# Folding the per-tile sums on VectorE instead of GpSimd in a recommender tower

## The diff under test

The function that folds a tile is taken from GpSimd, and VectorE's own (once for the last tile alone) takes any tile. Tiles 0, 1 and 2 are folded by VectorE in groups 9, 17 and 25, in steps 4, 11, 12 and 14. The last tile's fold stays where it was.

```diff
-FOLD_AT, FOLD_GROUPS = {4: 0, 11: 1}, {22: 0, 24: 1, 26: 2}
+FOLD_AT = {4: 0, 11: 1, 12: 2, 14: 3}
 # gpsimd
-            def fold_tile(t, step):
-                s_t = (s1, s2)[step // 2]
-                out = (f1[:, t * P:(t + 1) * P], f2b[:, t, :])[step // 2]
-                if t or step:
-                    pool.wait_ge(mlp_fold, 4 * t + step)
-                if step == 0:
-                    pool.wait_ge(c1_free, GROUPS_TILE * (t + 1))
-                if step == 2:
-                    pool.wait_ge(final_steps, 2 * GROUPS_TILE * (t + 1))
-                if step % 2 == 0:
-                    nc.gpsimd.tensor_tensor(out=s_half[:, :], in0=s_t[:, t, 0:2 * P], in1=s_t[:, t, 2 * P:4 * P],
-                                            op=ALU.add).then_inc(mlp_fold, 1)
-                else:
-                    nc.gpsimd.tensor_tensor(out=out, in0=s_half[:, 0:P], in1=s_half[:, P:2 * P],
-                                            op=ALU.add).then_inc(mlp_fold, 1)
...
                     add_products(D_GROUP * g + c)
-                    if g in FOLD_GROUPS:
-                        fold_tile(FOLD_GROUPS[g], c)
 # vector
-            def fold_last_tile(step):
-                t = TILES - 1
+            def fold_tile(t, step):
                 s_t = (s1, s2)[step // 2]
                 out = (f1[:, t * P:(t + 1) * P], f2b[:, t, :])[step // 2]
-                dve.wait_ge(mlp_fold, 4 * t + step)
                 if step % 2 == 0:
                     if step:
                         dve.wait_ge(final_steps, 2 * GROUPS_TILE * (t + 1))
+                    if t or step:
+                        dve.wait_ge(mlp_fold, 4 * t + step)
                     nc.vector.tensor_tensor(out=s_half[:, :], in0=s_t[:, t, 0:2 * P], in1=s_t[:, t, 2 * P:4 * P],
                                             op=ALU.add).then_inc(mlp_fold, 1)
                 else:
+                    dve.wait_ge(mlp_fold, 4 * t + step)
                     nc.vector.tensor_tensor(out=out, in0=s_half[:, 0:P], in1=s_half[:, P:2 * P],
                                             op=ALU.add).then_inc(mlp_fold, 1)
...
                     if g >= 1 and s in FINISH_AT:
                         finish(g - 1, FINISH_AT[s])
-                    if g == GROUPS - 1 and s in FOLD_AT:
-                        fold_last_tile(FOLD_AT[s])
+                    if g > GROUPS_TILE and g % GROUPS_TILE == 1 and s in FOLD_AT:
+                        fold_tile(t - 1, FOLD_AT[s])
+                    if g == GROUPS - 1 and FOLD_AT.get(s, 2) < 2:
+                        fold_tile(TILES - 1, FOLD_AT[s])
...
             finish(GROUPS - 1, 0)
             finish(GROUPS - 1, 1)
-            fold_last_tile(2)
-            fold_last_tile(3)
+            fold_tile(TILES - 1, 2)
+            fold_tile(TILES - 1, 3)
```

## The computation

```python
e = jnp.stack([tbl_0[ids[:, 0]], ..., tbl_31[ids[:, 31]]], axis=1)     # 512 x 32 x 32
x0 = prev = e
for W in (filter_0, filter_1):                                         # 128 maps each
    z = jnp.einsum('bhd,bmd->bhmd', x0, prev)
    b, h, m, d = z.shape
    z = z.reshape(b, h * m, d)
    cur = jax.nn.relu(jnp.einsum('bpd,pn->bnd', z, W[0]))
    prev = cur
    outs.append(cur)
z = jnp.sum(jnp.concatenate(outs, axis=1), axis=-1)                    # sum over the 32 dimensions d
h = jnp.concatenate([z, dense_ctx], axis=1)
h = jnp.maximum(h @ W_top1 + b_top1, 0.0)
h = jnp.maximum(h @ W_top2 + b_top2, 0.0)
y = h @ W_top3
```

## The kernel as it stood

| | |
|---|---|
| time, median of 3 runs | 918.47 us (918.28 to 918.69) |
| profiled execution | 918.28 us, span 916.2 us |
| PE busy | 869.9 us (95%) |
| DVE busy | 746.0 us (81%) |
| ACT busy | 768.7 us (84%) |
| POOL busy | 743.5 us (81%) |
| chain that ended last | PE 94%, POOL 3%, ACT 1% |

### Its profile

The page is one execution under the profiler, slowest core; times in us unless marked ns, Lnnn a source line. Parts: engine busy times, 40 slices in busy tenths (PEclk is TensorE's granted clock), DMA queues, the critical chain, the costliest instruction groups (busy, mean ns, idle before and its releaser), DMA issues.

```text
span 916.2 us, 14313 instructions
## 1 busy us (share of the span) xinstructions
PE 869.9 (95%) x3869; PEld 708.1 (77%) x3869; DVE 746.0 (81%) x2361; ACT 768.7 (84%) x2459; POOL 743.5 (81%) x620
## 2 busy tenths in 40 slices
PE   1279999999999999999999999999999999999998
PEld 0158888888888888888888888888888888888874
DVE  3238888898888888888888888888888888888892
ACT  1379988999899889998998899989988999898862
POOL 6779888988888889888888898877877778777670
PEclk9999999999999999999999999999999999999999
DMA  6000000000000000000000000000000000000000
GB/s 181 14 11 3 4 3 4 4 4 3 4 3 4 3 3 4 4 3 4 2 4 3 4 4 4 3 3 1 2 1 0 1 1 1 1 1 1 1 1 0
DMA packets 9356, 6.93 MB, mean 8 GB/s; under 512 B 4267, under 2 KB 7947, under 8 KB 9276
## 3 DMA queue, kind: packets, MB, share of 16 engines
q0 software_dynamic: 4096, 2.11, 1.5%
q1 hardware_dynamic: 4021, 3.35, 1.4%
q10 hardware_dynamic: 1158, 0.57, 0.2%
HBM read 6.02 MB, written 0.00 MB: 7 GB/s over the span
## 4 chain that ended last, share of the span: by engine, by line
PE 94%; POOL 3%; ACT 1%; issue 1%; DMA 1%; DVE 0%
PE bank L336 26%; PE bank L340 25%; PE bank L337 25%; PE bank L316 3%; PE bank L327 3%; PE bank L328 3%; PE bank L330 3%; POOL sb_emb L213 3%; PE bank L308 1%; PE bank L406 1%; PE bank L322 1%; PE bank L442 1%; PE bank L397 1%; ACT sb_prod L561 1%; PE bank L398 0%
## 5 line engine op out<-in xcount | busy, mean ns | idle before, releaser
L561 ACT ACTIVATE sb_prod<-bank,sb_emb 128x128 f32<-128x128 f32 x2048 | 578.4, 378 | 81.6 <-PE bank L340 76.6
L756 DVE SCALAR_TENSOR_TENSOR sb_acc<-bank,sb_emb,sb_acc 128x128 f32<-128x128 f32 x1792 | 503.7, 344 | 53.0 <-PE bank L340 51.5
L336 PE MATMUL bank<-sb_w_hi,sb_c_hi 128*128 128x512 f32 x1024 | 403.2, 394 | 0.7 <-ACT sb_c_hi L543 0.7
L340 PE MATMUL bank<-sb_w_hi,sb_c_lo 128*128 128x512 f32 x1024 | 399.6, 390 | 0.0
L337 PE MATMUL bank<-sb_w_lo,sb_c_hi 128*128 128x512 f32 x1024 | 399.3, 390 | 0.0
L222 POOL TENSOR_TENSOR sb_gpair<-sb_prod 128x1024 f32<-128x1024 f32 x128 | 307.5, 2403 | 98.1 <-ACT sb_prod L561 97.8
L340 PEld LDWEIGHTS bank<-sb_w_hi,sb_c_lo 128*128 128x128 f32 x1024 | 192.2, 188 | 41.6 <-DVE sb_c_lo L693 0.4
L336 PEld LDWEIGHTS bank<-sb_w_hi,sb_c_hi 128*128 128x128 f32 x1024 | 192.5, 188 | 41.0 <-ACT sb_c_hi L543 1.0
L337 PEld LDWEIGHTS bank<-sb_w_lo,sb_c_hi 128*128 128x128 f32 x1024 | 192.7, 188 | 40.1
L225 POOL TENSOR_TENSOR sb_gsum<-sb_gpair 128x512 f32<-128x512 f32 x128 | 175.8, 1374 | 10.0
L213 POOL DMA_INDIRECT sb_emb<-tbl,sb_ids x128 | 122.8, 959 | 28.0 <-issue 15.5
(11 more groups left out here) (99 smaller groups left out, 398.3 us busy)
## 6 DMA issues: line engine op xcount, KB each, us to landing
sb_emb<-tbl,sb_ids POOLq DMA_INDIRECT x128, 2.4
sb_wt<-W_top SPq DMA_DIRECT2D x2, 512.0 KB
sb_w0m<-w_a ACTq DMA_DIRECT2D x1, 256.0 KB
sb_w0m_b<-w_b ACTq DMA_DIRECT2D x1, 256.0 KB
sb_wt_d<-W_top SPq DMA_DIRECT2D x1, 96.0 KB
sb_ids<-ids SPq DMA_DIRECT2D x1, 64.0 KB, 2.9
sb_dense<-dense_ctx SPq DMA_DIRECT2D x1, 32.0 KB
sb_w0t<-w_a ACTq DMA_DIRECT2D x1, 24.0 KB
```

Source lines behind the costliest of these rows:

```text
L336: nc.tensor.matmul(bank[:, :], hi, w1_hi[:, cols], start=True, stop=False)
L340: nc.tensor.matmul(bank[:, :], lo, w1_hi[:, cols], start=False, stop=True).then_inc(full, 1)
L561: last_product = nc.scalar.activation(prod[:, k % PROD_RING, cols], bank[:, cols], ACT.Copy, scale=emb[:, t, h, d0 + c:d0 + c + 1])
L756: nc.vector.scalar_tensor_tensor(out=so_far, in0=bank[:, j * MAPS:(j + 1) * MAPS], scalar=emb[:, t, h, d:d + 1], in1=before, op0=ALU.mult, ...
```

## Forecast, written ahead of the run

TensorE was taken to bound the kernel, with VectorE's spare time absorbing the moved folds. The sum was 918.5 + 0 - 0 = 918.5 us, 8 times in 10 between 917.9 and 919.6 us.

## Measured

Slower: a run takes 0.53% more time than it did.

The changed kernel takes 924.04 us (median of 6 runs, 923.68 to 924.38) against 918.99 us before (918.28 to 919.73): 1.0053 times the time, 95% interval 1.0043 to 1.0063, so 4 to 5.8 us slower. The profiled execution of it has a span of 922.4 us. Its start differs from the earlier one too: the first products begin 1.2 us later (57.12 us after the start against 55.91), ahead of anything that the change touches.

What follows compares the result with a forecast made beforehand.

Steps and rivals of the forecast that it cites:

- TensorE bounds the kernel: Where the change acts: TensorE busy for all 27.00 us of a steady stretch, VectorE 23.5 us, GpSimd 23.8 us.
- freeing GpSimd of 7.2 us: GpSimd loses four adds for each of three tiles, 2.4 us a tile; they filled waiting time, so the gain is nothing.
- the strongest way to the slower side: Stretched folds at steps 11, 12 and 14: TensorE waits 1 us in each of three groups, ending at 921.5 us.
- the size of a fold on VectorE: Four adds in groups 9, 17 and 25: 1.4 to 4.4 us a tile, 4 to 13 us over the kernel.
- the 1.45 us that one add of the last tile showed: A step in the last tile's group, in the busy stretch, already bears this length, and TensorE shows no pause there.
- TensorE's pauses put at 0: The three moved folds add 3 x 0 us to the end in the likeliest case.
- The spare 3.5 us a group: VectorE's room in a 27 us steady stretch, about one group of 16 steps, to take the folds.
- the three banks: Three result banks of buffer between TensorE and VectorE, set against folds of 1.4 to 4.4 us a tile.

## Looking back

### Why the prediction was wrong

**The main cause.** The kernel became slower (918.99 to 924.04 us) because two of the four adds that VectorE took over for each tile read both inputs from SBUF while GpSimd's large add (2.40 us, every fourth step) was running, and each was held until that add ended: 1.86 and 2.42 us instead of 0.28. This took 3.7 us more of VectorE's time (1.86 + 2.42 - 2 x 0.28) within four steps. TensorE twice found the bank that it was to fill next not yet read out by VectorE, and stood still; each of the three groups with a moved fold became 1.70 us longer, 5.1 us in all, and the interval of the measured difference is 4 to 5.8 us. With those two adds replaced by a reduction that reads one tensor, at the same steps, the kernel took 919.37 us beside 919.21 us for the kernel before, although each reduction read as many elements as the add: the first took 0.41 us inside a large add, and the second then came in GpSimd's gap. With the adds cut to 32 of their 128 columns there and the rest done elsewhere, they still took 1.76 and 2.31 us and the kernel 923.45 us.

By the Trainium skill, "SBUF — State Buffer", section "Who interferes with whom", a VectorE instruction with two SBUF inputs contends with a GpSimd instruction that reads SBUF, the second to start blocks fully, and `tensor_reduce` never contends on trn2. The traces here agree: the held adds end 0.15 us after GpSimd's, and the reduction takes 0.41 us in the middle of one.

**What was right.** The prediction was that nothing changes (918.5 us, 917.9 to 919.6 with a chance of 8 in 10). It said that TensorE bounds the kernel, and that freeing GpSimd of 7.2 us brings nothing; both hold, since the three variants in which the two narrow adds aren't both held took 918.74 to 919.37 us. It also named the strongest way to the slower side: stretched adds let VectorE fall behind, and TensorE waits 1 us in each of three groups (921.5 us), with a chance of 7% for anything slower by over 0.2%. That way was taken, at 1.70 us a group; what stretches the adds, GpSimd's own instruction, it didn't name.

**The step that failed: the size of a fold on VectorE.** It was put at 1.4 to 4.4 us a tile, the top from the 1.45 us that one add of the last tile showed. That figure was taken as the worst price of such an add, when it was the rest of GpSimd's large add at the moment of arrival, as GpSimd's row in the kernel before shows:

```profile
880.89 2.46 POOL L222 TENSOR_TENSOR sb_gpair<-sb_prod 128x1024 f32<-128x1024 f32 x1 [0.50 <-ACT sb_prod L561]
```

VectorE's add began 1.16 us later, at 882.05, and ended at 883.50, 0.15 us after GpSimd's. The bound is the length of the other engine's instruction, here 2.4 us. The four adds of a moved tile measured 0.47 + 1.86 + 0.54 + 2.42 = 5.3 us in the first tile, 5.3 in the second and 6.2 in the third, above the stated worst case each time: the engines keep nearly one rhythm, and a step meets nearly the same part of GpSimd's work in each group.

**The step that failed with it: TensorE's pauses put at 0 because the last tile's fold causes none.** In the loaded stretch that tile has one add that was held for more than 1 us; its last add comes at the very end, beside an idle GpSimd (0.29 us). The moved folds have two within four steps. One alone is indeed free: with only the second add moved into the next group, the first still took 1.86 us and the kernel 918.74 us. And the second clash was made by the first: with only the first add moved to step 6, the second, still in step 14, began 0.59 us ahead of GpSimd's large add instead of 0.13 us behind it, took 0.28 us, and the kernel took 918.79 us. The spare 3.5 us a group and the three banks were set beside a load of four adds without following where in the group they meet GpSimd's. The last tile's group is also a lighter one, as it has no next group whose low parts VectorE must make; what that alone is worth was not measured.

**What stays open.** No run here separates two readings of the limit: that two long holds close together are too much for the three banks, or that four adds of 5.3 us are more than the 3.5 us spare in a group. With only the second add moved, the adds left in the third tile's group still took 3.8 us (1.22 + 2.04 + 0.53), the two held ones seven steps apart, and TensorE had no pause; that speaks for the first reading, but no run was made to test it.

### What to carry to other kernels

Before an add is moved to VectorE, count its SBUF inputs and lay the chosen step over GpSimd's timeline: an add with both inputs in SBUF that started beside GpSimd's large add took as long as that add's remainder, however small it was itself (1.76 us for 32 columns). When an instruction in a profile is several times its own undisturbed length and ends with another engine's instruction, suspect a wait whose price is set by the other's length, and test it by making the instruction smaller. A buffer that swallows one such delay says nothing about two in a row, and a late engine can drift into the next clash. Two ways round it cost nothing here: a step that lies in the other engine's gap (918.79 us with the first add moved there), and a form with one SBUF input (919.37 us).

### What the runs showed of the hardware that was not expected

The length of a held add has almost nothing to do with its size: 32 columns took 1.76 and 2.31 us, 128 columns 1.86 and 2.42 us. The profile shows the wait inside the instruction's duration, not as idle time before it. A reduction over pairs 128 columns apart, f32, took 0.41 to 0.42 us for 256 elements, three times inside GpSimd's large add and three times in its gap, and can stand in for an add of two halves of a tile. The hold works the other way as well: the same GpSimd add of 512 columns takes 1.29 us as a rule and 1.61 to 1.63 us when VectorE's 0.84 us finishing add, with two SBUF inputs, is running as it starts, as in this row of GpSimd's timeline of the kernel after, where that add ran from 306.62 to 307.46 us:

```profile
306.99 1.61 POOL L224 TENSOR_TENSOR sb_gsum<-sb_gpair 128x512 f32<-128x512 f32 x1
```
